# A graph layer's sum over nodes: three of eight chunks as rounded matrix plus remainder

**Profiler page.** One profiled execution on the slowest core, in us unless ns is written; L12 is line 12 of the kernel. 1 busy time (PEld: TensorE's weight loads), 2 busy tenths in 40 slices (PEclk: granted clock), 3 DMA queues, 4 the chain that ended last, 5 costly groups with the idle time before them and its releaser, 6 DMA issues.

```text
span 447.0 us, 5202 instructions
## 1 busy us (share of the span) xinstructions
PE 419.4 (94%) x1726; PEld 303.4 (68%) x1726; DVE 285.4 (64%) x456; ACT 213.9 (48%) x263; POOL 228.2 (51%) x114
## 2 busy tenths in 40 slices
PE   7189999999999999999999999999999999999980
PEld 7066767677677767777676777677676776776660
DVE  6954743787557844787547864588437875562665
ACT  3264455443845355542745356633754437342261
POOL 1539632893348723885338813685438823451112
PEclk9589999999999999999999999999999999999996
DMA  7343362212721345132612226222532126320011
GB/s 241 118 142 128 107 193 90 78 65 94 235 96 47 95 136 193 47 94 94 228 54 94 94 95 195 86 86 93 158 132 93 48 94 188 95 94 0 0 50 47
DMA packets 21422, 48.23 MB, mean 108 GB/s; under 512 B 2080, under 2 KB 11040, under 8 KB 21280
## 3 DMA queue, kind: packets, MB, share of 16 engines
q1 hardware_dynamic: 21408, 48.05, 32.9%
HBM read 43.85 MB, written 4.19 MB: 107 GB/s over the span
## 4 chain that ended last, share of the span: by engine, by line
PE 88%; DVE 6%; DMA 1%; POOL 1%; ACT 1%; SPq 1%; issue 1%; DVEq 0%; POOLq 0%; ACTq 0%
PE ps_c L340 28%; PE ps_n L309 25%; PE ps_m L287 22%; PE ps_s L299 7%; PE ps_m L357 3%; PE ps_m L405 1%; DMA gates<-w_c_in 1%; PE ps_s L357 1%; PE ps_s L365 1%; POOL rstd L994 1%; POOL d_lo L1013 1%; DVE gates L831 1%; ACT a_f L515 0%; DVE adj_ring L893 0%; DVE s_aug L734 0%
## 5 line engine op out<-in xcount | busy, mean ns | idle before, releaser
L682 DVE TENSOR_TENSOR a_f<-a_f,adj_ring 128x1024 f32<-128x1024 f32 x64 | 113.8, 1779 | 123.7 <-ACT a_f L515 123.7
L515 ACT ACTIVATE a_f<-ps_s 128x1024 f32<-128x1024 f32 x64 | 65.5, 1023 | 122.2 <-PE ps_s L299 121.4
L309 PE MATMUL ps_n<-a_f,msg 128*128 128x512 f32 x256 | 120.2, 592 | 0.0
L1013 POOL TENSOR_TENSOR d_lo<-d_f,d_hi 128x1038 fp32r<-128x1038 f32 x24 | 70.8, 2950 | 72.8 <-ACT d_hi L534 72.8
L340 PE MATMUL ps_c<-d_hi,w_hi 128*128 128x512 f32 x184 | 73.4, 399 | 2.8 <-POOL d_lo L1013 1.5
L340 PE MATMUL ps_c<-d_lo,w_hi 128*128 128x512 f32 x184 | 73.7, 400 | 0.0
L340 PE MATMUL ps_c<-d_hi,w_lo 128*128 128x512 f32 x184 | 73.5, 399 | 0.0
L309 PEld LDWEIGHTS ps_n<-a_f,msg 128*128 128x128 f32 x256 | 48.3, 189 | 36.3 <-issue 30.7
L1009 POOL TENSOR_TENSOR d_f<-h_f 128x1038 f32<-128x1038 f32 x24 | 63.9, 2664 | 11.4 <-ACT h_f L527 10.6
L299 PE MATMUL ps_s<-score_r,score_l 128*128 128x512 f32 x128 | 62.3, 568 | 0.0
L1018 POOL TENSOR_TENSOR c_lo<-c_f,c_hi 128x512 fp32r<-128x512 f32 x8 | 10.4, 1294 | 64.6 <-ACT c_hi L564 64.6
(11 more groups left out here) (193 smaller groups left out, 689.9 us busy)
## 6 DMA issues: line engine op xcount, KB each, us to landing
adj_ring<-adjT_in SPq DMA_DIRECT2D x64, 512.0 KB, 3.3
x_f<-xT_in SPq DMA_DIRECT2D x8, 512.0 KB, 3.9
x_gate<-xT_in SPq DMA_DIRECT2D x8, 512.0 KB, 4.4
out<-gates SPq DMA_DIRECT2D x16, 256.0 KB, 2.5
gates<-w_c_in SPq DMA_DIRECT2D x1, 1088.0 KB, 6.0
gates<-w_ih_in SPq DMA_DIRECT2D x2, 192.0 KB, 7.2
gates<-w_hh_in SPq DMA_DIRECT2D x1, 192.0 KB, 7.5
gates<-w_c_in SPq DMA_DIRECT2D x1, 64.0 KB, 3.0
```

What stands on the lines that cost most here:

```text
L309: mm = pe.matmul(o, msg[p][:, c * P:(c + 1) * P], r, start=(c == 0), stop=(c == NC - 1))
L515: act.activation(a_f[c % ABUF][:], ps_s[:], ACT.Exp, scale=-1.0).then_inc(exp_done, 1)
L682: dve.tensor_tensor(a_f[c % ABUF][:], a_f[c % ABUF][:], adj_ring[:, c % SLOTS, :], ALU.mult).then_inc(masked, 1)
L1013: pool.tensor_tensor(d_lo[d][:], d_f[:], d_hi[d][:].bitcast(F32), ALU.subtract).then_inc(d_lo_set[d], 1)
```

**Timings so far.**

- median of 3 runs: 448.71 us (448.67 to 449.35)
- profiled execution: 448.79 us, span 447.0 us
- TensorE matmuls busy: 419.4 us (94%)
- VectorE busy: 285.4 us (64%)
- GpSimd busy: 228.2 us (51%)
- ScalarE busy: 213.9 us (48%)
- TensorE's share of the chain that ended last: 88%
- mean granted TensorE clock: 0.975

**Task.**

```python
h = relu(bn(conv1d(xc, conv1_w)))                   # width 1
h = bn(conv1d(h, conv2_w, pad=8))                   # width 17
x_conv = transpose(relu(h + xc))
s = x @ w_se.T + b_se                               # 3 values a node
dist = sq[:, :, None] + sq[:, None, :] - 2 * einsum('bnd,bmd->bnm', s, s)
A = exp(-dist) * mask                               # 1024 x 1024
msg = relu(x @ w_msg.T + b_msg)
x_nmp = einsum('bnm,bmd->bnd', A, msg)              # the sum over nodes
# then a GRU cell of [x_conv, x_nmp] and x (gates r, z, n), and a layer norm
```

**Modification.** For chunks 0, 1 and 2 of each batch, the masked exponential is rounded by ScalarE (`a_hi`) and its remainder is taken by VectorE (`a_lo`); the messages of these chunks are rounded and split in the same way (`msg_hi`, `msg_lo`). TensorE sums such a chunk in six rounded matmuls, three products for each of two banks. Chunks 3 to 7 stay as they were. Four new tiles are allocated; `a_hi` and `a_lo` have two buffers each.

```diff
+SPLIT = 3
...
+        a_hi = [sb(f"a_hi{k}", [P, N], F32R) for k in range(2)]
+        a_lo = [sb(f"a_lo{k}", [P, N], F32R) for k in range(2)]
+        msg_hi = sb("msg_hi", [P, SPLIT * P], F32R)
+        msg_lo = sb("msg_lo", [P, SPLIT * P], F32R)
...
-                pe.wait_ge(masked, b * NC + c + 1)
-                for o, r in zip(banks(ps_n), banks(a_f[c % ABUF])):
-                    mm = pe.matmul(o, msg[p][:, c * P:(c + 1) * P], r, start=(c == 0), stop=(c == NC - 1))
+                if c < SPLIT:
+                    at = slice(c * P, (c + 1) * P)
+                    k = c % 2
+                    pe.wait_ge(msg_lo_set, b + 1)
+                    pe.wait_ge(a_lo_set, b * SPLIT + c + 1)
+                    for w, a, s in ((msg_hi, a_hi[k], 0), (msg_lo, a_hi[k], 1), (msg_hi, a_lo[k], 2)):
+                        for o, r in zip(banks(ps_n), banks(a)):
+                            mm = pe.matmul(o, w[:, at], r, start=(c == 0 and s == 0), stop=False)
+                else:
+                    pe.wait_ge(masked, b * NC + c + 1)
+                    for o, r in zip(banks(ps_n), banks(a_f[c % ABUF])):
+                        mm = pe.matmul(o, msg[p][:, c * P:(c + 1) * P], r, start=False, stop=(c == NC - 1))
                 mm.then_inc(nmp_done, 1)
...
+            def a_high(b, c, first):
+                if not (first and c < 2):
+                    act.wait_ge(nmp_done, b * NC + c - 1 if c >= 2 else (b - 1) * NC + SPLIT)
+                act.wait_ge(masked, b * NC + c + 1)
+                act.copy(a_hi[c % 2][:], a_f[c % ABUF][:]).then_inc(a_hi_set, 1)
...
                 act.activation(msg[p][:], msg_f, ACT.Relu).then_inc(msg_set, 1)
+                if reused:
+                    act.wait_ge(nmp_done, (n - 1) * NC + SPLIT)
+                act.activation(msg_hi[:], msg_f[:, 0:SPLIT * P], ACT.Relu).then_inc(msg_hi_set, 1)
...
                     exps(b, c, first)
+                    if 0 < c <= SPLIT:
+                        a_high(b, c - 1, first)
...
+            def a_low(b, c):
+                dve.wait_ge(a_hi_set, b * SPLIT + c + 1)
+                dve.tensor_tensor(a_lo[c % 2][:], a_f[c % ABUF][:], a_hi[c % 2][:].bitcast(F32),
+                                  ALU.subtract).then_inc(a_lo_set, 1)
+
+            def msg_low(n, p):
+                dve.wait_ge(msg_set, n + 1)
+                dve.wait_ge(msg_hi_set, n + 1)
+                dve.tensor_tensor(msg_lo[:], msg[p][:, 0:SPLIT * P], msg_hi[:].bitcast(F32),
+                                  ALU.subtract).then_inc(msg_lo_set, 1)
...
                     mask(b, c)
+                    if 0 < c <= SPLIT:
+                        a_low(b, c - 1)
+                    if c == 7 and not last:
+                        msg_low(b + 1, 1 - p)
...
+            msg_low(0, 0)
             runs(dve, batch)
```

More of the change, by code:

```diff
@@ L192, in build @@
         n_act = sem("n_act")
+        a_hi_set = sem("a_hi_set"); a_lo_set = sem("a_lo_set"); msg_hi_set = sem("msg_hi_set"); msg_lo_set = sem("msg_lo_set")
         masked = sem("masked"); x_m2_set = sem("x_m2_set")
```

**After the run.** Slower: a run takes 6.1% more time than it did.

The changed kernel takes 476.39 us (476.35 to 476.45, 4 runs) against 448.69 us (4 runs) of the kernel before: 27.7 us slower, ratio 1.061 with an interval of 1.060 to 1.063. The profiled execution took 476.39 us, with a span of 474.6 us.

What follows compares the result with a forecast made beforehand. TensorE, busy 419.4 of 447.0 us, was taken to bound the kernel. Stalls less savings, 12.6 us over seven batches plus 6 in the first, made 18.6 us, of which 15 were taken: 464 us, range 452 to 473 us.

Steps and rivals of the forecast that it cites:

- The saving: TensorE's sum, 24 chunks: six rounded matmuls take 1.38 us against 1.72 us for a 32-bit chunk, saving 8.2 us.
- The waits: TensorE, before sums of rounded chunks: late remainders stall it some 2.8 us per middle batch, 7 us in the first.
- The quieter stretches: Pauses of GpSimd into which a delayed chain may fall: 15 us taken of the 18.6 us net loss.
- The step that failed: TensorE's total of stalls less savings: 12.6 us in seven batches plus 6 in the first, 18.6 us, 15 taken.
- The copies and the split lie in slack: ScalarE and VectorE: rounding copies and the split of the messages fit in slack; no time was added for them.
- The way to the other side: VectorE's subtractions at undisturbed 1.2 us: middle batches gain 1.0 us each, first loses 4.5, kernel 446 us; faster: chance 0.09.

**Why the prediction had the direction right and the size wrong.**

The kernel became slower by 27.7 us, to 476.4 us; 464 us was forecast, with a range up to 473 us.

**Main cause.** TensorE, which had hardly a gap, now has to wait for the remainder of the rounded matrix: ten waits, 23.1 us in all. Behind seven of them its granted clock falls, which costs 11.2 us more; the rounded matmuls save 8.2 us. That it is a matter of where the remainder is made, and not of the rounded matmuls or of the added work as such, is shown by one run: with the same copies, subtractions and matmuls, but each copy and subtraction in the step of its own mask instead of behind the next chunk's exponential and mask, the kernel took 441.58 us, 6.9 us faster than before the change.

**The saving: right.** The prediction took 1.72 us for a 32-bit chunk and 1.38 us for six rounded matmuls, 8.2 us over 24 chunks. After the change a chunk without a wait takes 1.38 us, and with each copy and subtraction in the step of its own mask 8.2 us less the 1.6 us of wait still there makes 6.6 us, of the 6.9 us gained.

**The waits: about right in sum, wrong in place.** Forecast were 2.8 us a middle batch, 1.4 us at the second and at the third rounded chunk alike, and 7 us in the first batch, 26.6 us in all, with 3.6 us taken off for stretches in which GpSimd is quieter. Measured are 2.18 us a batch, in six of the seven later batches to the hundredth and 2.27 us in the last, all at the second chunk, and 2.13, 1.75 and 3.91 us in the first batch, 7.8 us. The mechanism was as named: VectorE's mask and subtraction, 1.22 us each alone, took 2.64 and 2.93 us beside GpSimd's work; the second chunk's wait came out longer than 1.4 us because the subtraction had been put at 2.3 us and the mask at 2.42 us. The third chunk, taken to be like the second, had its mask and subtraction in 1.22 us each, because the wait before it let GpSimd get through with its work. When the second chunk's wait was taken away, by holding GpSimd back or by moving that one copy and subtraction alone, the third waited 3.14 or 2.88 us, and the time was 483.9 and 477.7 us. The quieter stretches that the prediction allowed for are what spared the third chunk, but they took off 1.4 us a batch, 9.8 us, and not 3.6 us in all; that the sum of the waits still came out near is in part luck, since the second chunk and the first batch waited longer than forecast. Without any wait for a remainder in middle batches, because the sum was moved one step later, the gates' operation of VectorE came up to 3.7 us late and the kernel took 483.7 us.

**The step that failed: a wait was counted at its own length.** The sum had only waits and savings; the clock was left out. After a wait the matmuls started 0.42 us apart instead of 0.23, the lower of the engine's two levels (1.2 and 2.4 GHz), for up to some 4 us. Two neighbouring batches of the changed kernel give the price, by the same gate operation of ScalarE in its timeline:

```profile
239.65 1.11 ACT L602 ACTIVATE gates<-ps_m,dv 128x1024 f32<-128x1024 f32 x1 [0.38 <-PE ps_m L293]
...
293.93 1.11 ACT L602 ACTIVATE gates<-ps_m,dv 128x1024 f32<-128x1024 f32 x1 [0.38 <-PE ps_m L293]
...
346.66 1.11 ACT L602 ACTIVATE gates<-ps_m,dv 128x1024 f32<-128x1024 f32 x1 [0.38 <-PE ps_m L293]
```

The first of the two stretches lasts 54.28 us, the second 52.73 us. Both hold one wait of 2.18 us, but the clock fell only in the first, as the mean granted clock (the last column but two) behind the wait of each shows:

```profile
254.72:259.30 4.58, 4.58 (x13) 3.63 (x14) 1.90 (x2) 1.88 (x3) 3.25 (x1) 0.65 0.00 0
```

```profile
308.90:313.60 4.70, 4.60 (x20) 3.77 (x21) 2.57 (x4) 2.54 (x4) 3.28 (x1) 1.00 0.00 1
```

So a fall costs 1.55 us on top of a wait of 2.18 us. With TensorE kept at matmuls that add nothing while it waited, and the data just as late, the kernel took 465.15 us: the falls, seven in all, cost 11.2 us together. That is the term that was missing: waits less savings were forecast as 15 us and came to 14.9 us. The sum is now 23.1 us of waits, less 8.2 us saved, plus 11.2 us of clock, 26.1 of the 27.7 us. Of the rest, an estimated 1.0 us is the slower restart behind each wait (where the clock had not fallen yet, the first two matmuls took up to 0.58 us there, 0.46 us elsewhere; ten times); the remaining 0.6 us was not traced.

The Trainium skill (TensorE: Matmul & The Clock Gate, section "What's actually happening") says that the array's clock is passed at one of two rates according to how busy TensorE has lately been. The run with the filled waits agrees: in the later batches only TensorE's activity in the wait was changed, and the mean granted clock went from 0.950 to 0.977.

**"The copies and the split lie in slack": not quite.** With all the added work kept, but the sum in 32-bit matmuls that don't wait for it, the kernel took 453.95 us, 5.3 us more than before; VectorE's gate operation came 0.7 us late in six batches, 4.1 us in all, and the rest was not traced. In the changed kernel itself no such wait shows.

**The way to the other side** was forecast as 446 us if the subtractions run undisturbed. A subtraction of 1.2 us alone would not have kept the middle batches free of a wait: in the trace of the kernel before, the mask's end at 233.96 and the sum's start at 234.92 leave it 0.96 us. With GpSimd held back the subtraction took 1.21 us and the wait was 0.46 us. The subtractions can be had undisturbed and in time, but by another order: with each in the step of its own mask the kernel took 441.58 us.

**What to carry to other kernels.**

When an engine that never idles gets a new operand, ask where in the other engines' fixed orders that operand is made, and put its making ahead of the next tile's work, in a stretch where the engine that slows it, here GpSimd, is quiet; moving the consumer, or a single one of several late operations, may only move the wait. Price a wait of a busy TensorE at its length plus what the clock may lose behind it, here 2.18 us plus 1.55 us in six of seven batches. And a wait of one step can be what keeps the next step free of one, so count the gain of removing it only after asking what then comes sooner.

**What the runs showed of the hardware that was not expected.**

- A wait of 2.18 us was enough for the granted clock to fall behind it in six of the seven later batches of the changed kernel (in the last of the six it was 2.27 us), and not in the remaining one, with the same wait. In the first batch two waits, of 2.13 and 1.75 us, were followed by matmuls at full rate.
- Matmuls that add nothing, with zero weights, held the granted clock at 1.00 behind a wait of the same length, and 11.2 us came back for them.
- GpSimd pays for VectorE's company as well, where VectorE began first: with the change its subtraction of 128 x 1024 values for the next batch's input took 3.24 us (median of 7), and in the middle batch read here it began 0.19 us behind an operation of VectorE; in the kernel before it took 2.40 us and began 1.03 us ahead of one.
